# First layer of a four-layer graph network: one nine-row product per block instead of two square ones, and a new order of the rows

### What does this kernel compute?

```python
def _L0_gnn_ref(inputs, relation, g_w, g_b, weight, bias):
    w_j, w_i, w_r = g_w[:d], g_w[d:2 * d], g_w[2 * d]
    sj, si = inputs @ w_j, inputs @ w_i
    res = si[:, :, None] + sj[:, None, :] + relation[None] * w_r + g_b
    agg = jnp.einsum('bij,bjd->bid', res, inputs)
    return agg @ weight + bias
# relation is adj; the second layer is graph attention masked by adj > 0,
# the third Chebyshev hops of adj (orders 1, 2), the fourth three hops of adj
x = _layernorm(x + _L0_gnn_ref(x, adj, ...), axis=-1)
x = _layernorm(x + _L1_gnn_ref(x, adj, ...), axis=-1)
...
```

### Which lines change?

`relation_mix` goes. In its place `rank_one` adds one matmul per row, whose contraction has nine rows: the factors (si of both batches and a constant one) and the matching rows of sums and bias, each in a high and a low rounded part. `turn_factors` transposes the factors (three transposes a pair), `other_factor` makes the nine rows for a pair with a 256-column f32 matmul for the bias and two 128-column ones. `input_sums` and `weighted_sums` go; the sums of x come from ScalarE's copies. The residual x is added by VectorE. Rows 0 to 4 of a pair now end together, after the factors are ready, and `first_hop` does its high parts before its low parts. Heads and dst of the previous pair stand one row sooner. GpSimd folds eight blocks to one for pair 0 and to four for the others. Maxima: 3 in pair 1, 13 in pair 2, 12 in pair 3 (before: 0, 16, 14), two more in the squares. ScalarE gets a copy of si per values unit, VectorE its low part. The weights of the fourth layer are loaded and summed later.

The diff, cut (pair 0's own order of work and the loads are left out):

```diff
--- before.py
+++ after.py
         SQ_TILES = {0: (0, 1), 1: (2, 3), 2: (4, 5), 3: (6, 7), 6: (8, 9), 7: (10, 11), 8: (12, 13), 9: (14, 15)}
         SQ_SHIFT = {3: 3, 5: 4, 10: 5, 13: 6}
-        SQ_MAXIMA = (1, 2, 5, 7, 0, 0, 0, 2, 3, 7, 0, 3, 1, 3, 0, 0)
-        MAXIMA_BEFORE = 4 * NB - 2
+        SQ_MAXIMA = (1, 2, 5, 7, 1, 1, 0, 2, 3, 7, 0, 3, 1, 3, 0, 0)
+        MAXIMA_BEFORE = 4 * NB - 4
         assert MAXIMA_BEFORE + sum(SQ_MAXIMA) == B * NB
...
-            def input_sums(p):
-
-                b = bank("mix", p)
-                pe.wait_ge(freed["a"], order[place["x", p, S - 1, 1]])
-                for s in range(S):
-                    for half in range(2):
-                        last = nc.tensor.matmul(ring[:, b, s * D:(s + 1) * D],
-                                                x_sum[:, s, half:half + 1].to_broadcast([P, P]), w0[:, 0:D],
-                                                start=(half == 0), stop=(half == 1))
-                ready(last, "mix", p)
+            def turn_factors(p):
+
+                pe.wait_ge(freed["d"], order[place["v", p, S - 1, 2]])
+                if p > 0:
+                    pe.wait_ge(fac_done, p)
+                for g in range(3):
+                    n = min(3, NB - 3 * g) * 32
+                    last = nc.tensor.transpose(att[0:n, 2, g * P:(g + 1) * P],
+                                               fac_plain[:, 3 * g * 32:3 * g * 32 + n], ident[:])
+                last.then_inc(fac_turned, 1)
 
             def weighted_inputs(p):
 
                 pe.wait_ge(z_ready, p + 1)
                 for s in range(S):
-                    for n in range(4):
+                    for n in range(PARTS[p]):
                         last = nc.tensor.matmul(att[:, 0, s:s + 1], weighted(p)[:, s, n, :], h_ext[:, 0, 0, D:D + 1],
-                                                start=(n == 0), stop=(n == 3))
+                                                start=(n == 0), stop=(n == PARTS[p] - 1))
                 last.then_inc(u_ready, 1)
 
-            def weighted_sums(p):
-                pe.wait_ge(u_copied, p + 1)
+            def other_factor(p):
+
+                pe.wait_ge(bias_made, 1)
+                if p > 0:
+                    pe.wait_ge(rhs_done, p)
+                to = att[0:PLACES, 1, 0:S * D].rearrange("p (s d) -> p s d", s=S)
+                nc.tensor.matmul(to, ident[:, 0:PLACES], bias0[:].unsqueeze(1).broadcast_to([P, S, D]),
+                                 start=True, stop=False, skip_group_check=True)
+                pe.wait_ge(lhs_made, p + 1)
                 for s in range(S):
-                    last = nc.tensor.matmul(att[:, 1, s * D:(s + 1) * D],
-                                            u_sb[:, s:s + 1].to_broadcast([P, P]), w0[:, 0:D], start=True, stop=True)
+                    last = nc.tensor.matmul(to[:, s, :], lhs[:, s, :, :].rearrange("p g c -> p (g c)"), w0[:, 0:D],
+                                            start=False, stop=True, skip_group_check=True)
                 last.then_inc(sum_ready, 1)
 
-            def relation_hop(p, ib):
+            def first_hop(p):
+
+                if p == 0:
+                    pe.wait_ge(freed["d"], order[place["at", 0, 1]])
+                b = bank("row", p, 0)
+                for jb in range(NB):
+                    if jb % 3 == 0:
+                        pe.wait_ge(v_hi_done, p * 2 * 3 + (S - 1) * 3 + jb // 3 + 1)
+                    for n, a in enumerate((at_hi, at_lo)):
+                        nc.tensor.matmul(ring[:, b, 0:S * D], a[:, jb, 0:P],
+                                         v_hi[:, jb, :, :].rearrange("p s d -> p (s d)"),
+                                         start=(jb == 0 and n == 0), stop=False)
+                for jb in range(NB):
+                    if jb % 3 == 0:
+                        pe.wait_ge(freed["d"], order[place["v", p, S - 1, jb // 3]])
+                    nc.tensor.matmul(ring[:, b, 0:S * D], at_hi[:, jb, 0:P],
+                                     v_lo[:, jb, :, :].rearrange("p s d -> p (s d)"), start=False, stop=False)
+
+            def relation_hop(p, ib, blocks=range(NB)):
+
                 if p == 0:
                     pe.wait_ge(freed["d"], order[place["at", ib, 1]])
-                b = bank("row", p, ib)
-                for jb in range(NB):
-                    if ib == 0 and jb % 3 == 0:
-                        pe.wait_ge(freed["d"], order[place["v", p, S - 1, jb // 3]])
+                b = bank("row", p, ib) if 0 in blocks else place["row", p, ib] % RING
+                for jb in blocks:
                     for n, (a, v) in enumerate(((at_hi, v_hi), (at_hi, v_lo), (at_lo, v_hi))):
                         nc.tensor.matmul(ring[:, b, 0:S * D], a[:, jb, ib * P:(ib + 1) * P],
                                          v[:, jb, :, :].rearrange("p s d -> p (s d)"),
                                          start=(jb == 0 and n == 0), stop=False)
 
-            def relation_mix(p, ib):
+            def rank_one(p, ib):
                 b = place["row", p, ib] % RING
                 if ib == 0:
-                    pe.wait_ge(freed["d"], order[place["mix", p]])
-                for s in range(S):
-                    last = nc.tensor.matmul(ring[:, b, s * D:(s + 1) * D], x_t0(p)[:, s, ib * P:(ib + 1) * P],
-                                            mix[:, s, :], start=False, stop=(s == S - 1))
-                ready(last, "row", p, ib)
+                    pe.wait_ge(fac_done, p + 1)
+                    pe.wait_ge(rhs_done, p + 1)
+                rows = slice(32 * (ib % 3), 32 * (ib % 3) + RANKS)
+                ready(nc.tensor.matmul(ring[:, b, 0:S * D], fac_t[rows, ib // 3, :], rhs_r[rows, :],
+                                       start=False, stop=True), "row", p, ib)
...
             for p in range(1, PAIRS):
                 values(p)
-                input_sums(p)
                 if p > 1:
                     turn_dst(S * p - S - 1)
-                for ib in range(0, 6, 2):
+                first_hop(p)
+                for ib in range(1, 4):
                     relation_hop(p, ib)
-                    relation_hop(p, ib + 1)
-                    if ib == 2:
-                        weighted_inputs(p)
-                    relation_mix(p, ib)
-                    relation_mix(p, ib + 1)
-                    if ib == 2:
-                        weighted_sums(p)
+                weighted_inputs(p)
+                turn_factors(p)
+                other_factor(p)
+                relation_hop(p, 4, range(NB - 1))
+                for ib in range(4):
+                    rank_one(p, ib)
+                relation_hop(p, 4, range(NB - 1, NB))
+                rank_one(p, 4)
                 if p == PAIRS - 1:
                     turn_shift(1)
                 turn(p - 1, 0)
-                relation_hop(p, 6)
-                relation_mix(p, 6)
+                relation_hop(p, 5)
+                rank_one(p, 5)
                 if p == 1:
                     pe.wait_ge(wsd_done, 1)
                 heads(p - 1, 0)
+                relation_hop(p, 6)
+                rank_one(p, 6)
+                turn_dst(S * p - S)
                 if p + 1 < PAIRS:
                     transposes_x(p + 1, 0)
+                else:
+                    turn(p - 1, 1)
                 relation_hop(p, 7)
-                relation_mix(p, 7)
-                turn_dst(S * p - S)
-                turn(p - 1, 1)
+                rank_one(p, 7)
                 if p + 1 < PAIRS:
+                    turn(p - 1, 1)
                     transposes_x(p + 1, 1)
                 heads(p - 1, 1)
...
+                nc.scalar.activation(lhs_rows[:, s, :, :, s], x_sum[:, s, 0:1].unsqueeze(1).broadcast_to([P, 3, 3]),
+                                     ACT.Identity, bias=x_sum[:, s, 1:2]).then_inc(lhs_begun, 1)
...
+                        nc.scalar.activation(fac_nr[:, b0:b0 + n, s:s + 7:6],
+                                             v_view(u % RING, n)[:, :, D:D + 1].broadcast_to([P, n, 2]), ACT.Copy)
...
-            def copy_weighted(p):
-                act.wait_ge(u_ready, p + 1)
-                nc.scalar.activation(u_sb[:], att[:, 0, 0:S], ACT.Copy).then_inc(u_copied, 1)
+            def copy_factors(p):
+                act.wait_ge(fac_turned, p + 1)
+                nc.scalar.activation(fac_t[:, 0:2, :], att[0:PLACES, 2, 0:2 * P].rearrange("p (g c) -> p g c", g=2), ACT.Copy)
+                nc.scalar.activation(fac_t[0:64, 2, :], att[0:64, 2, 2 * P:3 * P], ACT.Copy).then_inc(fac_done, 1)
+
+            def rhs_high(p):
+                act.wait_ge(sum_ready, p + 1)
+                nc.scalar.activation(rhs_r, att[0:PLACES, 1, 0:S * D], ACT.Copy).then_inc(rhs_hi_done, 1)
...
                             in1=v_hi[:, b0:b0 + n, s, :].bitcast(F32), op0=ALU.mult, op1=ALU.subtract)
-                        nc.vector.tensor_copy(s_j[:, b0:b0 + n, s, :], src[:, :, D + 1:D + 2]).then_inc(freed["d"], 1)
```

(246 more changed lines are left out.)

49 lines of the change are left out of this document (31 added, 18 removed).

### What does the profiler show before the change?

How to read it: one execution, slowest core, us unless ns; L and a number is a source line. 1 busy time by engine, 2 the same in 40 slices (tenths; PEclk the granted TensorE clock), 3 DMA queues, 4 the chain that set the end, 5 groups by cost and what they waited for, 6 DMA issues and landing times.

```text
span 860.3 us, 14993 instructions
## 1 busy us (share of the span) xinstructions
PE 845.1 (98%) x6131; PEld 792.9 (92%) x6131; DVE 556.9 (65%) x1374; ACT 287.4 (33%) x588; POOL 178.1 (21%) x238
## 2 busy tenths in 40 slices
PE   8999999999999999999999999999999999999996
PEld 7999999989888899999999999999988888888885
DVE  4577588998899976787678768551433244335555
ACT  5152625264262352425452544342123133210000
POOL 4144425141242530231023102210110000002222
PEclk9999999999999999999999999999999999999998
DMA  7533324055666795200210000000940000490123
GB/s 267 137 136 129 118 98 149 26 216 177 228 238 243 238 310 166 69 8 1 75 50 26 1 1 2 1 2 1 288 105 1 1 1 1 129 248 15 33 66 98
DMA packets 80595, 88.09 MB, mean 102 GB/s; under 512 B 3760, under 2 KB 68336, under 8 KB 79504
## 3 DMA queue, kind: packets, MB, share of 16 engines
q1 hardware_dynamic: 70144, 53.32, 21.0%
q0 software_dynamic: 9664, 33.69, 11.1%
q10 hardware_dynamic: 720, 0.13, 0.1%
HBM read 54.53 MB, written 32.60 MB: 101 GB/s over the span
## 4 chain that ended last, share of the span: by engine, by line
PE 75%; DVE 14%; DMA 5%; ACT 3%; issue 1%; POOL 1%; SPq 0%; POOLq 0%; DVEq 0%; ACTq 0%
PE ring L749 16%; PE att L698 11%; PE ring L773 10%; PE ring L810 9%; PE ring L647 9%; PE ring L712 5%; PE ring L718 3%; DVE r_plain L1338 3%; DVE r_plain L1335 3%; DVE unwanted_plain L1316 2%; PE ring L785 2%; PE ring L796 2%; PE ring L674 2%; PE ring L656 1%; ACT r_plain L1038 1%
## 5 line engine op out<-in xcount | busy, mean ns | idle before, releaser
L749 PE MATMUL ring<-r,at_hi 128*128 128x256 f32 x1024 | 191.8, 288 | 0.0
L749 PEld LDWEIGHTS ring<-r,at_hi 128*128 128x128 f32 x1024 | 159.0, 192 | 0.0
L749 PE MATMUL ring<-r,at_lo 128*128 128x256 f32 x512 | 144.9, 283 | 0.0
L698 PE MATMUL att<-h_ext_plain,r_plain 128*128 128x129 f32 x1024 | 122.4, 276 | 1.7 <-ACT r_plain L1038 1.3
L698 PEld LDWEIGHTS att<-h_ext_plain,r_plain 128*128 128x128 f32 x1024 | 118.3, 192 | 3.5 <-ACT r_plain L1038 3.1
L1038 ACT ACTIVATE r_plain<-r_plain,e_d 128x1024 f32<-128x1024 f32 x64 | 73.4, 1150 | 101.1 <-DVE r_plain L1338 101.1
L749 PEld LDWEIGHTS ring<-r,at_lo 128*128 128x128 f32 x512 | 97.9, 191 | 0.0
L647 PE MATMUL ring<-r,at_hi 128*128 128x256 f32 x512 | 94.4, 286 | 0.5 <-DVE xq L1297 0.3
L1616 POOL TENSOR_TENSOR neg_m<-mv,minus_t 128x8 f32<-128x8 f32 x24 | 13.0, 540 | 359.6 <-DVE mv L1365 170.4
L1316 DVE CUSTOM_DVE_ANT_0 unwanted_plain<-r_plain 128x1024 bf16<-128x1024 bf16 x64 | 84.1, 1315 | 1.4
L773 PE MATMUL ring<-at_hi,r 128*128 128x512 f32 x256 | 82.2, 395 | 0.4
(11 more groups left out here) (152 smaller groups left out, 1446.2 us busy)
## 6 DMA issues: line engine op xcount, KB each, us to landing
r_plain<-shift_row SPq DMA_DIRECT2D x8, 1024.0 KB, 5.3
plain_kept<-r POOLq DMA_DIRECT2D x16, 512.0 KB, 5.0
square_kept<-r POOLq DMA_DIRECT2D x32, 256.0 KB, 4.0
r_plain<-in_adj_dram SPq DMA_DIRECT2D x8, 512.0 KB, 8.9
transposed_kept<-at_hi POOLq DMA_DIRECT2D x8, 512.0 KB, 4.3
transposed_kept<-at_lo POOLq DMA_DIRECT2D x8, 512.0 KB, 4.9
r_plain<-dst_row SPq DMA_DIRECT2D x8, 512.0 KB, 4.1
r_plain<-in_adj_dram POOLq DMA_DIRECT2D x8, 512.0 KB, 5.0
```

The lines of the kernel that those rows point to most:

```text
L698: last = nc.tensor.matmul(att[:, k0, k * (D + 1):(k + 1) * (D + 1)], pt(g)[:, (b0 + k) * P:(b0 + k + 1) * P], h_ext[:, b % S, jb, :], star ...
L749: nc.tensor.matmul(ring[:, b, 0:S * D], a[:, jb, ib * P:(ib + 1) * P], z(hop, lo)[:, jb, :], start=(jb == 0 and n == 0), stop=False)
```

### What were the times without the change?

| | |
|---|---|
| median of 3 runs | 862.85 us |
| the profiled execution, its own time | 862.41 us |
| its span | 860.3 us |
| TensorE busy | 845.1 us (98%) |
| VectorE busy | 556.9 us (65%) |
| ScalarE busy | 287.4 us (33%) |
| GpSimd busy | 178.1 us (21%) |
| mean granted TensorE clock | 0.997 |
| first layer, about | 0 to 178 us |
| spreading one dst row, issue to landing | 4.1 us (median) |

### Faster or slower?

Change in run time: -0.42%.

The changed kernel takes 859.66 us (median of 6 runs, 858.51 to 860.54), the kernel before 863.08 us in the runs beside it: ratio 0.9958, 95% interval 0.9945 to 0.9971. So it is faster by 3.4 us, a third of the 10.4 us that were forecast. The profiled execution took 858.51 us; its span is 856.7 us against 860.3.

What follows compares the result with a forecast made beforehand. TensorE was taken to bound the first layer: 21.1 us removed, 8.7 added, net 12.4 less; 862.85 - 12.4 + 2 (small copies) + 2 (low parts) - 2 (start and pair 3) = 852.5 us, range 848.5 to 857.5.

Steps and rivals of the forecast that it cites:

- TensorE bounds the first layer: First layer: TensorE busy 40.70 of 40.70 us in pair 2, 40.38 of 41.80 in pair 3; work removed saves time, barring new waits.
- The nine-row product at 0.12 us, 3.8 us for 32: First layer: 32 added nine-row matmuls, each priced like a row matmul of 256 columns, 0.12 us, together 3.8 us.
- nothing is lost behind the first layer: Squares to first Chebyshev hop: the forecast sum simply holds no term for added time there.
- 2 us of small copies: First hop of each pair: extra small copies on ScalarE and VectorE make it wait some 0.5 us a pair, 2 us in all.
- 2 us for the low parts of pair 2: Start of pair 2: three maxima ending pair 1 await a dst row crossing DMA and delay the low parts, estimated 2 us.
- The 2 us gained at the start and in pair 3: Fewer maxima ahead of pair 3 give back up to 1 us of 1.4 idle; no start wait for si weights, about 1.
- the input sums, counted elsewhere: First layer: four stretches of input sums at 0.89 us leave TensorE's queue, 3.6 us of the 21.1 removed.

### Why was the prediction wrong?

It forecast 852.5 us, between 848.5 and 857.5; the kernel took 859.66.

**That TensorE bounds the first layer, and that what leaves its queue leaves the time: right.** With the nine-row product left out, TensorE reached the squares 3.9 us sooner and the kernel took 854.21 instead of 859.66 us.

**The nine-row product at 0.12 us, 3.8 us for 32: this is the step that failed.** It was priced as a matmul of 256 columns over all rows. Measured, a lone one (one that stands between matmuls over all rows) takes 0.31 us and lengthens what follows by up to 0.19 (the heads 1.98 instead of 1.79 us), some 0.46 in all. The first five of a pair, four in a row and a fifth three matmuls later, add 1.09 us to the 2.88 of the 24 matmuls of a row that stand around them (3.97 us from 112.01 to 115.98 in pair 2). That is 1.09 and three times 0.46, some 2.5 us in each of pairs 1 to 3, and 1.55 in pair 0 by the same count: 9.0 us, 5.2 more than forecast. The old products cost 3.7 us a pair by the same count, so the replacement saves 1.2 us a pair and not 2.6, and a row with a lone product almost nothing (3.35 against 3.39 us). The cause is the change between matmuls over all rows and matmuls in a strip of 32: with the same product over 96 rows, behind the same waits, a lone one took 0.12 us, what followed was not lengthened, a row with its product took 3.07 us, and the kernel took 857.1 us; and few rows alone are not dear, as four nine-row products in a row, in three strips, took 0.42 us together, against 0.31 for a lone one. By the Trainium skill, TensorEngine Tiling (Array Packing), under Key Properties, "Changing tiling mode (not just tile) drains the TensorE"; the traces agree so far as the change of mode costs time and the change of strip does not. This is the main cause of the gap of 7.2 us. Its size is less certain than its kind: 5.2 us by the count; about 4.3 us if the 1.2 us by which pair 3, free of waits and at full clock, was shorter over 96 rows is taken for pairs 1 to 3 and the count's 0.6 for pair 0; and only 2.6 us came back in the median of the 96-row kernel, in whose trace two stretches at half clock and longer waits took the rest.

**That nothing is lost behind the first layer: wrong, a term left out.** The sum has no term for the two maxima that VectorE does more while TensorE squares the matrix. The stretch from the squares to the first Chebyshev hop grew from 134.1 to 136.2 us, although VectorE had been idle for some 12 us of it. With those two alone moved there the kernel before took 865.06 instead of 863.64 us, 1.4 us more, and in its trace the stretch was 1.4 us longer; with two others left out of that kernel nothing was gained (863.05). The rest of the 2.1 us is not explained: with the two left out of the changed kernel, the squares were shorter by 2.2 us and a wait for the transfer of the last squares took 1.7 of it back.

**The waits given back, 2 us of small copies and 2 us for the low parts of pair 2: the second right in kind, both too large.** The low parts did wait for the dst row and three maxima, and TensorE 1.2 us for them; pair 2 is 1.2 us longer than before in spite of less work. With the three maxima put behind the low parts that wait went and one of 2.1 us came for the factors of the nine rows, so the queue and not the dst row alone made it. The small copies cost less than 0.5 us a pair (0.2 us of wait at the first hop of pair 2, none at those of pairs 1 and 3). In all, pairs 1 to 3 have 2.6 us of new waits against 4 forecast. Not foreseen was a wait of 0.8 us in pair 1 for GpSimd's sums, of which TensorE had always been later before.

**The 2 us gained at the start and in pair 3: right or better.** Row 0 of pair 0 began at 17.32 instead of 18.96 us; 0.9 of the 1.6 us is the input sums, counted elsewhere, so some 0.75 is this term. Pair 3 had no gap at all (37.60 of 37.60 us busy), which is 1.4 us where up to 1 was forecast; with less work it is 3.8 us shorter.

Together, from 852.5: 5.2 for the product and 2.1 for the stretch behind give 859.8, against 859.66 measured. That this closes so well is partly luck: the product may be 4.3 instead of 5.2, the waits were over-priced by some 1.4 us, and the clock of the last section, perhaps 1 us, is in none of the terms.

### What carries over to other kernels?

Price a matmul by its rows as well as its columns: one over nine rows, between matmuls over all rows, cost 0.46 us here and not 0.12. Gather such products into one burst (four took 0.42 us here, and the edges of the burst some more), or spread the operands over more rows: over 96 rows one cost what its columns say. That kernel gave wrong values; one with zeros in the places that must not count was not run. Before work is moved to an engine that looks idle in a later stretch, ask when its idle time falls: here 1.4 of 2.5 us moved came out at the end, although 12 us stood idle, and taking as much away in another place gave nothing. And price an operation by what runs beside it: a maximum of 1.22 us took 2.8 to 3.3 us while GpSimd made its sums.

### What did the runs show of the hardware that was not expected?

TensorE's clock fell to half for 3.4 us at a time, ahead of the squares, in the traces of all four variants of the changed kernel (the product over 96 rows, the product left out, two maxima of the squares left out, the three maxima of pair 1 later), each time behind a wait of TensorE of 0.8 to 2.2 us in pair 1 or 2. In none of the three traces of the kernel before and its variants did it fall there; these have no wait in pairs 1 and 2. With the product over 96 rows, the granted clock (third number from the right) around two waits of TensorE (busy us behind the comma):

```profile
66.00:68.00 2.00, 1.24 (x12) 1.18 (x11) 0.00 (x0) 0.00 (x0) 2.00 (x4) 1.00 0.06 25
68.00:72.00 4.00, 4.00 (x21) 3.67 (x22) 0.45 (x3) 0.92 (x3) 0.92 (x2) 0.57 0.98 383
...
96.00:98.00 2.00, 0.58 (x4) 0.52 (x4) 1.96 (x9) 0.00 (x0) 0.00 (x0) 1.00 0.01 4
98.00:99.50 1.50, 1.30 (x9) 0.99 (x8) 1.50 (x8) 1.33 (x5) 0.00 (x0) 0.88 0.00 0
99.50:103.00 3.50, 3.50 (x20) 3.50 (x20) 3.46 (x9) 2.43 (x7) 2.53 (x1) 0.56 0.46 145
```

TensorE was idle for 0.8 us of the first stretch and 1.4 us of 96 to 98, and after each wait ran at 1.2 instead of 2.4 GHz for 3.4 us, which by an estimate costs up to 1.7 us more than the wait itself. A wait does not always bring it: the profiled execution of the changed kernel has such waits, of 0.8 and 1.2 us, and full clock behind both. One such stretch is 0.2% of the mean clock. Of the six runs of the changed kernel the two with a mean of 0.997 and 0.998 took 858.51 and 858.80 us, the four with 0.996 took 859.4 to 860.54. So the new waits probably cost the median another 1 us; that is argued from these numbers, and no run isolates it.
